# Layer 1's projected output in another bank, and four moves in the order of the work, in a two-layer attention and feed-forward kernel

### What does this kernel compute?

```python
x = x + _L0_xattn_ref(_layernorm(x), ctx, ctx, Wq, Wk, Wv, Wo)       # 16 heads of 8, rotary embedding, softmax
x = x + _L0_ffn_ref(_layernorm(x), W1, b1, W2, b2)                   # ternary weights, relu, 128 -> 512 -> 128
x = x + _L1_xattn_ref(_layernorm(x), ctx, ctx, mask, ...)            # 16 query heads, 4 key heads, mask, a layer norm
                                                                     # of the output ahead of its projection
x = x + _L1_ffn_ref(_layernorm(x), wg_red, wg, w1, b1, w2, b2)       # 8 experts, each token goes to the best one
```

### Which lines change?

Layer 1's projected output `OUTX` moves from bank 7, where the transposed maxima lie, to bank 6, where the projected queries and keys and the base logits lie, and the waits move with it. GpSimd computes layer 1's output rstd in the odd step behind the split of the maxima, where it was at the end of the even step. Two of the six slot transfers of a pair are issued in the even step, where all six were issued in the odd one. In the feed-forward stage a pair's early step of layer 1 comes ahead of the down projection on TensorE, ahead of the relus on ScalarE and ahead of the pair's own work on VectorE, but for the last pair; TensorE's wait for the last addition of layer 0 comes ahead of the first down projection.

```diff
-SLOT_ORDER = (0, 1, 2, 4, 3, 5)
+FIRST_SLOTS, LAST_SLOTS = (0, 2), (1, 4, 3, 5)
-        OUTT, OUTP, OUTX = bank[7][:, 0:128], bank[7][:, 136:264], bank[7][:, 128:264]
+        OUTT, OUTP, OUTX = bank[7][:, 0:128], bank[7][:, 136:264], bank[6][:, 272:408]
...
-                def stack_both(k):
+                def stack_first(k):
...
                         sp.wait_ge(sem("q_high"), high)
                         sp.wait_ge(sem("k_high"), high)
-                        for s in SLOT_ORDER:
-                            if s == SLOT_ORDER[1]:
-                                sp.wait_ge(sem("q_pieces"), middle)
-                                sp.wait_ge(sem("k_pieces"), middle)
-                            if s == SLOT_ORDER[4]:
+                        sp.wait_ge(sem("q_pieces"), middle)
+                        for s in FIRST_SLOTS:
+                            sp.dma_start(rows_of(stack[b], s), both_pieces(b, s)).then_inc(sem(f"stacked{L}{b}"), 16)
+
+                def stack_last(k):
...
+                        sp.wait_ge(sem("k_pieces"), middle)
+                        for s in LAST_SLOTS:
+                            if s == LAST_SLOTS[2]:
                                 sp.wait_ge(sem("q_pieces"), low)
                                 sp.wait_ge(sem("k_pieces"), low)
                             sp.dma_start(rows_of(stack[b], s), both_pieces(b, s)).then_inc(sem(f"stacked{L}{b}"), 16)
...
                     if j % 2 == 0:
                         blank_max(j + 4)
+                        stack_first(j + 4)
                     else:
-                        stack_both(j + 3)
+                        stack_last(j + 3)
...
                 def max_transpose(t):
 
-                    if not isinstance(t, int) or t - 3 <= B:
-                        pe.wait_ge(sem("attn_added"), count((t + T0) - 3))
+                    if L == 0 and (not isinstance(t, int) or t - 3 <= B):
+                        pe.wait_ge(sem("attn_added"), count(t - 3))
...
-                def out_project(t):
+                def qk_read(k):
+
+                    if k % 2 == 0 and is_pair(pair(k + 6)):
+                        pe.wait_ge(sem("base_read"), pair(k + 6) + 1)
+                    elif k % 2 == 1 and is_pair(pair(k + 5)):
+                        pe.wait_ge(sem("k_full"), pair(k + 5) + P0 + 1)
+
+                def out_project(t, k):
                     if is_batch(t):
 
-                        if is_batch(t + 3):
-                            pe.wait_ge(sem("negmaxT_ready"), t + T0 + 4)
+                        if L == 0 and is_batch(t + 3):
+                            pe.wait_ge(sem("negmaxT_ready"), t + 4)
+                        if L:
+                            qk_read(k + 2)
+                            pe.wait_ge(sem("attn_added"), t + T0)
...
                 def step(p, b):
+                    last = isinstance(p, int) and p == PAIRS - 1
                     transposes(p + 2, b)
                     up(p + 1, 1 - b)
+                    if not last:
+                        run_early(early, p)
+                    if isinstance(p, int) and p == 0:
+                        pe.wait_ge(sem("attn_added"), B)
                     down(p, b)
-                    run_early(early, p)
+                    if last:
+                        run_early(early, p)
...
                     pe.wait_ge(sem("ln_folded"), 3)
-                    pe.wait_ge(sem("attn_added"), B)
...
-            body_loop(pe, step, START, {B: first_transposes, B + 1: first_up})
+            def first_products():
+                first_transposes()
+                first_up()
+
+            body_loop(pe, step, START, {B + 1: first_products})
...
                     evac_xnT(p + 2, b)
+                    run_early(early, p)
                     relus(p + 1, 1 - b)
-                    run_early(early, p)
...
                     split_max(t + 1, j + 1)
                     k, which = (j + 4, 1) if j % 2 == 0 else (j + 5, 0)
+                    if L and j % 2 == 1:
+                        out_rstd((t - 3) // 2)
                     cut(k, which)
...
-                        if j % 2 == 0:
-                            out_rstd((t - 2) // 2)
...
                         else:
+                            if k % 2 == 1 and is_pair(pair(k + 9)):
+                                dve.wait_ge(sem("q_full"), pair(k + 9) + P0 + 1)
+                            elif k % 2 == 0 and is_pair(pair(k + 8)):
+                                dve.wait_ge(sem("k_full"), pair(k + 8) + P0 + 1)
                             dve.wait_ge(sem("x_biased"), pair_of(t, k) + 1)
                             dve.wait_ge(sem("out_rstd"), 2 * (t // 2) + 2)
...
                 def step(p, b):
+                    if p < PAIRS - 1:
+                        run_early(early, p)
                     stats_of(p + 4, b)
                     normalise(p + 3, 1 - b)
                     if p in biases:
                         biases[p]()
                     add(p)
                     x_stats(p)
-                    run_early(early, p)
+                    if p == PAIRS - 1:
+                        run_early(early, p)
```

More of the change, by code:

```diff
@@ L393, in blank_max @@
                         sp.dma_start(rows_of(Qs[b], MAXROW), nothing).then_inc(sem(f"stacked{L}{b}"), 16)
-                def stack_both(k):
+                def stack_first(k):
                     p, b = pair(k), turn(k)
                     if is_pair(p):
-                        high, middle, low = known(p + P0 + 1), known(3 * (p + P0) + 1), known(3 * (p + P0) + 3)
+                        high, middle = known(p + P0 + 1), known(3 * (p + P0) + 1)
                         sp.wait_ge(sem("q_high"), high)
                         sp.wait_ge(sem("k_high"), high)
-                        for s in SLOT_ORDER:
-                            if s == SLOT_ORDER[1]:
-                                sp.wait_ge(sem("q_pieces"), middle)
-                                sp.wait_ge(sem("k_pieces"), middle)
-                            if s == SLOT_ORDER[4]:
+                        sp.wait_ge(sem("q_pieces"), middle)
+                        for s in FIRST_SLOTS:
+                            sp.dma_start(rows_of(stack[b], s), both_pieces(b, s)).then_inc(sem(f"stacked{L}{b}"), 16)
+                def stack_last(k):
+                    p, b = pair(k), turn(k)
+                    if is_pair(p):
+                        middle, low = known(3 * (p + P0) + 1), known(3 * (p + P0) + 3)
+                        sp.wait_ge(sem("k_pieces"), middle)
+                        for s in LAST_SLOTS:
+                            if s == LAST_SLOTS[2]:
                                 sp.wait_ge(sem("q_pieces"), low)
@@ L760, in step @@
                     scoresT(t, 1, j)
-                    out_project(t - 2)
+                    out_project(t - 2, j - 2)
                     regroup(t - 1)
```

### Where does the old version spend its time?

How to read it: one execution, slowest core, us unless ns; L and a number is a source line. 1 busy time by engine, 2 the same in 40 slices (tenths; PEclk the granted TensorE clock), 3 DMA queues, 4 the chain that set the end, 5 groups by cost and what they waited for, 6 DMA issues and landing times.

```text
span 588.9 us, 20065 instructions
## 1 busy us (share of the span) xinstructions
PE 482.2 (82%) x6238; PEld 373.1 (63%) x6239; DVE 399.2 (68%) x1248; ACT 354.7 (60%) x872; POOL 372.0 (63%) x755
## 2 busy tenths in 40 slices
PE   3769899999777999887889888987887742999993
PEld 2447676777555898774555555555554432999992
DVE  6777788888984686326588788778788654444441
ACT  4346787888564555543676666677665632666661
POOL 6886877787722576656566687667887453455542
PEclk9688999999998999989999899799999975999997
DMA  6664445454327600033544433444443114333430
GB/s 168 161 125 110 105 115 128 102 127 124 84 64 237 178 1 0 2 82 89 126 108 106 105 104 106 112 110 122 126 129 92 35 38 150 85 100 95 101 92 27
DMA packets 102163, 59.94 MB, mean 102 GB/s; under 512 B 20338, under 2 KB 98178, under 8 KB 102098
## 3 DMA queue, kind: packets, MB, share of 16 engines
q1 hardware_dynamic: 98738, 51.79, 35.0%
q0 software_dynamic: 2784, 6.82, 3.3%
q10 hardware_dynamic: 576, 0.53, 0.3%
HBM read 19.90 MB, written 8.81 MB: 49 GB/s over the span
## 4 chain that ended last, share of the span: by engine, by line
PE 34%; DVE 19%; issue 17%; POOL 11%; SPq 9%; DMA 7%; ACT 1%; DVEq 0%; POOLq 0%; ACTq 0%
DVE negmax L1451 7%; DMA stack<-pieces 5%; PE scoreT L791 5%; PE bank L801 5%; PE score L642 3%; SPq L475 3%; PE bank L691 2%; SPq L485 2%; PE score L608 2%; SPq L480 2%; POOL pieces L1201 2%; SPq L409 2%; PE bank L731 1%; PE bank L550 1%; POOL orstd L1226 1%
## 5 line engine op out<-in xcount | busy, mean ns | idle before, releaser
L1451 DVE TENSOR_REDUCE negmax<-score 128x8 f32<-128x1024 f32 x128 | 156.4, 1222 | 58.1 <-PE score L642 55.9
L970 ACT ACTIVATE P<-scoreT 128x1024 f32<-128x1024 f32 x128 | 131.6, 1028 | 67.3 <-PE scoreT L660 36.1
L691 PE MATMUL bank<-P,Vc 128*32 128x128 f32 x2048 | 72.6, 285 | 1.0 <-issue 0.7
L1340 POOL DMA_INDIRECT out<-by x39 | 40.3, 1033 | 49.5 <-issue 28.7
L691 PEld LDWEIGHTS bank<-P,Vc 128*32 128x32 f32 x2048 | 54.3, 113 | 15.7 <-issue 10.6
L642 PE MATMUL score<-stack 64*128 64x128 bf16 x1024 | 52.8, 225 | 13.8 <-DMA stack<-pieces 9.5
L642 PEld LDWEIGHTS score<-stack 64*128 64x128 bf16 x1024 | 30.0, 96 | 46.1 <-issue 26.4
L1201 POOL TENSOR_TENSOR pieces<-full,pieces 128x256 bf16<-128x256 f32 x63 | 43.2, 686 | 11.6 <-ACT pieces L950 11.1
L1204 POOL TENSOR_TENSOR pieces<-rest,pieces 128x256 bf16<-128x256 f32 x63 | 43.3, 687 | 4.9
L986 ACT COPY negpT<-bank 128x128 bf16<-128x128 bf16 x64 | 17.0, 266 | 47.3 <-PE bank L721 40.1
L865 PE MATMUL bank<-M,P 128*128 x312 | 43.5, 282 | 0.3 <-ACT P L1104 0.3
(11 more groups left out here) (219 smaller groups left out, 1301.4 us busy)
## 6 DMA issues: line engine op xcount, KB each, us to landing
stack<-pieces SPq DMA_DIRECT2D x192, 128.0 KB, 2.5
ctxT<-in_ctxT SPq DMA_DIRECT2D x32, 128.0 KB, 2.3
XB<-expert_rows SPq DMA_DIRECT2D x39, 66.0 KB
XA<-expert_rows SPq DMA_DIRECT2D x39, 64.0 KB
XR<-in_x SPq DMA_DIRECT2D x4, 512.0 KB, 4.8
stack<-blank SPq DMA_DIRECT2D x32, 64.0 KB, 2.0
stack<-negpT SPq DMA_DIRECT2D x64, 32.0 KB, 1.9
M<-in_M SPq DMA_DIRECT2D x1, 2048.0 KB, 9.3
```

The source lines that it names most:

```text
L691: mm = nc.tensor.matmul(PVOUT[VCOL * i:VCOL * (i + 1), half * 128:(half + 1) * 128], Vc[:, k % BODY, at:at + VCOL], P32[:, 2 * p_slot(L, k ...
L970: nc.scalar.activation(P32[:, at:at + 2, :], SCORET[:], ACT.Exp, scale=SCALE).then_inc(sem("exp_done"), 1)
L1340: nc.gpsimd.indirect_dma_start(out=out, out_offset=bass.IndirectOffsetOnAxis(ap=at_, axis=0), in_=by[r][:, 0:D], in_offset=None).then_inc( ...
L1451: nc.vector.tensor_reduce(negmax[:, k % 2, :, half * HQ:(half + 1) * HQ], SCORE[:].rearrange("p r (h k) -> p r h k", h=HQ), AX.X, ALU.max, ...
```

### How fast was the old version?

| what | value |
| --- | --- |
| median of 3 executions | 587.51 us (587.24 to 589.65) |
| the profiled execution's own time | 590.75 us |
| its span in the profile | 588.9 us |
| mean granted TensorE clock | 0.939 |
| TensorE busy | 482.2 us (82%) |
| VectorE busy | 399.2 us (68%) |
| ScalarE busy | 354.7 us (60%) |
| GpSimd busy | 372.0 us (63%) |

### Did it help?

Run time went down by 6.2%.

The changed kernel takes 552.57 us (median of 10 executions, 549.77 to 556.76) against 588.72 us for the kernel before on the same chip (median of 10, 586.86 to 594.94). The ratio is 0.9376, with a 95% interval of 0.9336 to 0.9417: 36 us less. The likeliest case of the forecast was 567 us, and its range began at 555 us.

The account below looks back on a forecast made before the run. Layer 1's attention was taken to be bounded by a loop between TensorE, VectorE and GpSimd, not one engine. The terms gave 587.5 - 13 - 5 - 3 = 566.5 us; predicted 567 us, between 555 and 580.

Parts of the forecast that it names:

- the bank and the rstd: Layer 1's attention: both TensorE waits at the transpose of the maxima go; a little over half of 23.7 us kept, 13 us.
- the feed-forward order: Feed-forward stage: about four TensorE gaps of 1.3 us close with the early step first; 5 us, earlier stage start included.
- the slot transfers: Both layers: two of six leave a step earlier; a third of TensorE's 9.5 us wait comes back, 3 us.
- The way to the other side: Layer 1: VectorE's addition waits for ScalarE's late q/k copies, some 0.7 us per step, near 592 us; slower had 0.06.

### Why was the prediction right in its direction and wrong in its size?

The forecast was 587.5 - 13 - 5 - 3 = 566.5 us, between 555 and 580: 13 us for the bank and the rstd (one over the standard deviation of layer 1's output), 5 for the feed-forward order, 3 for the slot transfers. Measured were 552.57 us, and the parts, added one after the other, gave 13.9 us (bank and rstd), 15.2 (slots) and 8.2 (feed-forward order) by the medians.

**The main cause of the outcome.** In layer 1 three things held TensorE in turn: VectorE's output addition in even steps (14.5 us of waits in the trace before), GpSimd's split of the maxima in odd steps (9.2 us), and, almost hidden at the old pace, the six slot transfers at the start of the next pair (4.5 us). Taking one away let the next take over; with all three away, TensorE and VectorE were each busy for 88% of layer 1. The time of layer 1's attention, in single traces, was 214.0 us before, 211.1 with the rstd moved alone, 209.6 with the slots alone, 203.2 with the bank alone, 202.9 with bank and rstd, 199.2 with all but the rstd, and 190.5 with bank, rstd and slots (190.2 with the feed-forward part too). That is 23.8 of the 38.6 us between the two traces' spans; the medians differ by 36 us. Single traces of the same stage differ by some 3 us, so 211.1 us is not shown to be a gain; the steps from 202.9 and from 199.2 to 190 us are well clear of that.

**The step that failed: the slot transfers, put at 3 us.** The forecast sized them by a third of the 9.5 us for which TensorE waited for them in the trace before, all of it in layer 0, as if a wait's length at the old pace were all that a transfer can cost. With bank and rstd changed and the slots as before, TensorE's wait for them at layer 1's first scores rose from 4.5 to 18.5 us and the kernel took 575.99 us; with the slots split over two steps as well, that wait fell to 1.2 us and the kernel took 560.78 us. So they were worth 15.2 us in that place. The two traces' spans differ by 18.2 us, as they lie off their medians by 2.5 and 0.5 us: layer 0 ends 5.8 us earlier (186.4 against 192.2), layer 1 is 12.4 us shorter, and the other two stages cancel.

The price stood in the trace before (duration of an issue, minimum, median and maximum in ns; then the time from issue to landing in us):

```profile
L409 SPq DMA_DIRECT2D stack<-pieces x192: 396/610/1819, 14.7 to 451.0; - x192
...
DMA to landing us min/median/max: 2.3/2.5/5.0
```

SyncE issues one transfer in 0.61 us (median) and it lands 2.5 us after. Six in a row thus need over 6 us from the first issue to the last landing, an estimate from 6 x 0.61 + 2.5, and all six were issued in the second of a pair's two steps. A pair took 12.3 us before and 10.8 us after, by the mean distance of layer 1's additions. In a pair of layer 1 with bank and rstd changed, SyncE took 5.14 us to issue the six; in the kernel after, it issues the remaining four in 2.64 us and the maxima (`negpT`) right behind them (start, us, line, transfers):

```profile
330.39 2.64 SPq L416 DMA_DIRECT2D stack<-pieces  x4
333.47 0.54 SPq L431 DMA_DIRECT2D stack<-negpT  x1
```

The Trainium skill, in "DMA: Bandwidth & Descriptors", section "Issuing engines are not separate DMA queues", says that the time a sequencer needs to start a transfer is usually small beside the transfer. Here one issue is a quarter of the time from issue to landing (0.61 to 2.5 us); six in a row took longer than one landing, and for them the measurement decides.

**Bank and rstd, put at 13 us.** Without the other parts they gave 13.9 us by the medians (589.89 to 575.99), so the size came out right, but by luck, since the reason was another. The forecast kept only a little over half of the two waits at the transpose (14.5 and 9.2 us) because VectorE and GpSimd were nearly as full as TensorE. VectorE did not hold it there: in the whole change it does the same work in a stretch 24 us shorter, and GpSimd is busy for 78% of it. What took the place of the two waits was the wait for the slot transfers, 18.5 us. That the two waits take turns was read rightly. With the bank alone (577.46 us) the wait for the split grew to 13.3 us, and with the rstd alone (588.11 us, ratio 0.9949 to 1.0036) the wait for the addition grew to 18.4 us and nothing was gained; put back in the whole change, the rstd costs 7.2 us (559.81 against 552.57) and the wait for the split is back with 13.5 us.

That TensorE and VectorE wait for each other over one bank was read from the kernel's own waits. The Trainium skill, in "PSUM — Partial Sum Buffer", section "PSUM bank collisions raise a hardware error", has the rule that accesses to PSUM are guarded by semaphores by the bank and its group of 32 partitions, and not by the address. No run here let them collide, so none shows it.

**The feed-forward order, put at 5 us.** Measured: 8.2 us by the medians, from 560.78 without it to 552.57 with it. The stage itself is 4.6 us shorter in the two traces (73.0 to 68.4 us; 73.0 to 76.4 in the six traces without this part and 68.4 in both with it). The rest is not shown to be its work: layer 0 ends 1.3 us earlier and the experts, where the kernels do not differ, take 2.0 us less, and both lie within what single traces differ by. The mechanism was right: the gaps of 1.3 us between down projection and early step are gone from the chain.

**The way to the other side did not happen.** It was that VectorE's addition would wait for ScalarE's copies of queries and keys out of the shared bank. In the kernel after, the only wait listed ahead of layer 1's addition is for GpSimd, 2.1 us in two waits. Its 592 us was not worked out either: 32 steps of 0.7 us on top of the 566.5 us give 588.9.

**Whether the granted clock did it.** In layer 1 it was 0.97 before and 1.00 after, and TensorE's busy time for almost the same number of matmuls fell from 168.57 us (2528 matmuls) to 159.24 (2525). In the two rows, before and after, stand the window and its length, the busy time of TensorE, its weight loads, VectorE, ScalarE and GpSimd, then the granted clock and what the DMA engines did:

```profile
275.00:480.00 205.00, 168.57 (x2528) 109.64 (x2522) 157.14 (x497) 131.74 (x299) 141.49 (x301) 0.97 0.39 102
```

```profile
259.00:440.00 181.00, 159.24 (x2525) 104.63 (x2521) 159.97 (x495) 132.15 (x300) 140.89 (x300) 1.00 0.43 114
```

The clock alone is not the cause: with the slots moved alone it stood at 0.99 and layer 1 at 209.6 us, with the rstd moved alone at 0.98 and 211.1 us, and with all but the rstd at 0.99 and 199.2. But it is part of the size. With bank and rstd alone it was 0.96, and 1.00 once the slots were added, and TensorE's busy time fell from 165.67 to 159.15 us between the two. So, as an estimate from these busy times, about 6 of the 12.4 us there, and about 9 of the 23.8 us in all, may have come through the clock. That part was not isolated, and whether the waits brought the lower clock is not shown.

### What carries over to other kernels?

A list of waits shows who came last at the old pace; before you price a change that removes the longest, ask who comes next, and price that one from its own durations (issue, count, landing) and not from its present wait. Changes that each measure as nothing or little can be worth a great deal together, when each removes one of several holds that take turns: the rstd's move was 0% alone and over 1% in company. Transfers that one engine issues in a burst went out one after the other here (six in 5.14 us, four in 2.64), so send early whichever already has its data.

### What did the runs show of the hardware that was not expected?

TensorE's granted clock fell inside a loop in which TensorE was over 80% busy (168.57 of 205 us). In the kernel before, three stretches of layer 1 of 3 us each (columns as in the rows on the clock above):

```profile
369.00:372.00 3.00, 1.75 (x46) 1.16 (x46) 2.79 (x12) 2.50 (x6) 1.70 (x6) 1.00 0.66 156
372.00:375.00 3.00, 2.90 (x28) 2.10 (x28) 1.90 (x5) 1.94 (x6) 2.84 (x6) 0.84 0.57 143
375.00:378.00 3.00, 3.00 (x25) 2.11 (x26) 2.03 (x12) 1.61 (x5) 2.63 (x8) 0.50 0.46 143
```

A stretch in which TensorE was busy for 1.75 of 3 us was followed by one at 0.50, the 1.2 GHz level, where 25 matmuls filled all of it. The longest wait of TensorE listed from 366 to 376 us was 1.3 us. In that kernel's chain the four masks of the scores took 0.34 us at 372.83 and 0.57 us at 376.76. The kernel after has no such fall: its granted clock is 1.00 in every stretch of 3 us from 259 to 439 us, all but the last steps of layer 1.
